# A transformer block with two cross attentions: the three closing iterations as one walk with its own order, a second set of buffers for one last stage, and context tables loaded once a batch

### What does this kernel compute?

```python
# x (4, 1024, 256), ctx_1024 (4, 154, 256), float32; 16 heads of 16
x = attention(ln32(x, ln1_s, ln1_b), ln32(x, ln1_s, ln1_b), Wq1, Wkv1, Wo1, bo1) + x   # self attention
x = attention(ln32(x, ln2_s, ln2_b), context, Wq2, Wkv2, Wo2, bo2) + x                 # cross attention
x = geglu_ff(ln32(x, ln3_s, ln3_b), Wff1, bff1, Wff2, bff2) + x
# geglu_ff: h = x @ Wff1 + bff1; lin, gelu = split(h); (lin * gelu * sigmoid(1.702 * gelu)) @ Wff2 + bff2
# second layer: one head of 256 over the same context
qp, kp, vp = q @ Wq.T + bq, k @ Wk.T + bk, v @ Wv.T + bv        # q = x, k = v = ctx_1024
x = softmax(qp @ kp.T) @ vp + q
```

### What was edited?

The iterations 21 to 23 are replaced by one walk, `walk_end`. It takes the steps of `m` (`mid` of chunk 15), `c` and `d` (`cross` of 14 and 15), `x`, `y` and `z` (`last` of 13, 14 and 15) in the order of one string, the same on all engines, and letters in it place the loads: `q` the q2 load for `d`, `i j k l` and `r s t u` the four DMA steps ahead of `y` and `z`. `last` of chunk 14 gets a second set of buffers, laid into those of self attention (vg, probs, ps_o, ps_max[1]), so that it can overlap the `last` of 13 and of 15. k2, v2, m3, m3_b and vp are loaded for the first chunk of each batch only; the waits are counted accordingly, m3 and vp with a semaphore of their own. The arithmetic and its amount are unchanged.

```diff
+END = NCH + ATT_LAG
+END_MID = NCH - 1
+END_CROSS = dict(c=NCH - 2, d=NCH - 1)
+END_LAST = dict(x=NCH - 3, y=NCH - 2, z=NCH - 1)
+END_LOADS = dict(q="d", i="y", j="y", k="y", l="y", r="z", s="z", t="z", u="z")
+END_ORDER = "mcxcccccxxccxccmxcmcxccxccccmmcccxccmxccmxxcmxccmcxxcccccxccxqxkxxixddxdddxdjddlxdxdddyydxdddyyxdddyzdddyyddddydddddyddddyyydryyyzystyzzzyyzyyzyuzzzzzzzzzzzzzyzzyyyzzzz"
+
+
+def in_end(o):
+
+    return o >= NCH - 3
+
+
+def last_set(o):
+
+    return int(o == NCH - 2)

...
+        vg_room = vg[:, :, :, :].rearrange("p g k n -> p (g k n)")
+        oT2s, den2s, x2s, xbs = [[x[:, :, :], vg_room[:, i * KD * CH:(i + 1) * KD * CH].rearrange("p (k s) -> p k s", k=KD)]
+                                 for i, x in enumerate((oT2, den2, x2, xb))]
+        hTs = [hT[:, :, :], probs[:, :, :, :].rearrange("p a g s -> p (a g) s")[:, 0:FM, :]]
+        oT2_rows_s = [oT2_rows, vg_room[:, 0:KD * CH].rearrange("p (i d) -> p i d", i=TT)]
+        p3s = [p3, pre_x[:, :, 0:CTX]]
+        p3Ts = [p3T, pre_yT[0:CT, :, :]]
...
-        last_banks = ([ps_last, ps_last], [ps_last, ps_max[0]])
+        ps_lasts = [ps_last, ps_o]
+        end_banks = [[ps_last, ps_max[0]], [ps_o, ps_max[1]]]
+
+        def last_banks(o):
+            return end_banks[last_set(o)] if in_end(o) else [ps_last, ps_last]
...
+        def walk_end(mid, cross, last, loads=lambda letter: None):
+
+
+            chains = {letter: cross(o) for letter, o in END_CROSS.items()}
+            chains.update({letter: last(o) for letter, o in END_LAST.items()})
+            chains["m"] = mid(END_MID, False)
+            for letter in END_ORDER:
+                if letter in END_LOADS:
+                    loads(letter)
+                else:
+                    next(chains[letter])
+            assert all(next(work, None) is None for work in chains.values())
...
-                sp.dma_start(k2[0:3 * DH, :, :], k2_s.rearrange("(e x) b n -> b x e n", e=H // KD)[b]
-                             ).then_inc(c_kv, 16)
+                if o % CPB == 0:
+                    sp.dma_start(k2[0:3 * DH, :, :], k2_s.rearrange("(e x) b n -> b x e n", e=H // KD)[b]
+                                 ).then_inc(c_kv, 16)
                 for i in range(3):
                     rows = slice((3 + i) * DH, (4 + i) * DH)
                     sp.dma_start(q2[rows, :, :], q2_s.rearrange(
                         "(o e d t) k s -> o t d e (k s)", o=NCH, e=H // KD, t=3)[o, STACK[0][i]]
                                  ).then_inc(c_q2stack, 16)
-                    sp.dma_start(k2[rows, :, :], k2_s.rearrange(
-                        "(e d t) b n -> b t d e n", e=H // KD, t=3)[b, STACK[1][i]]).then_inc(c_kv, 16)
+                    if o % CPB == 0:
+                        sp.dma_start(k2[rows, :, :], k2_s.rearrange(
+                            "(e d t) b n -> b t d e n", e=H // KD, t=3)[b, STACK[1][i]]).then_inc(c_kv, 16)
+                if o % CPB:
+                    return
                 sp.wait_ge(c_av, o * 4)
                 sp.dma_start(v2[:, :, :], v2_s.rearrange("(b a p) n -> b p a n", b=B, p=CT)[b]).then_inc(c_v2, 16)
...
             def load_last(o):
-                sp.wait_ge(c_s3, o)
-                load_sums(oT2, o2_rows(o), c_o2)
-                b = o // (S // CH)
-                sp.dma_start(m3_b[:, :], m_s[D:D + 1, :].rearrange("a (b n) -> b a n", b=B)[b]).then_inc(c_o2, 16)
-                sp.dma_start(m3[:, :, :], m_s[0:D, :].rearrange("(k p) (b n) -> b p k n", p=P, b=B)[b]).then_inc(c_o2, 16)
+                sp.wait_ge(c_ost, (o + 1) * 32)
+                if o != NCH - 2:
+                    sp.wait_ge(c_s3, min(o, NCH - 2))
+                load_sums(oT2s[last_set(o)], o2_rows(o), c_o2)
+                if o % CPB:
+                    return
+                b = o // CPB
+                sp.dma_start(m3_b[:, :], m_s[D:D + 1, :].rearrange("a (b n) -> b a n", b=B)[b]).then_inc(c_tab, 16)
+                sp.dma_start(m3[:, :, :], m_s[0:D, :].rearrange("(k p) (b n) -> b p k n", p=P, b=B)[b]).then_inc(c_tab, 16)

             def load_last_inv(o):
-                sp.wait_ge(c_s3, o)
+                if o != NCH - 2:
+                    sp.wait_ge(c_s3, min(o, NCH - 2))
                 sp.wait_ge(c_inv[1], (o + 1) * 16)
-                load_inv(den2, o2_rows(o), c_o2)
+                load_inv(den2s[last_set(o)], o2_rows(o), c_o2)
+                if o % CPB:
+                    return
                 sp.wait_ge(c_av3, o)
                 sp.dma_start(vp[:, :, :], vp_s.rearrange("(b a p) n -> b p a n", b=B, p=CT)[
-                    o // (S // CH)]).then_inc(c_o2, 16)
+                    o // CPB]).then_inc(c_tab, 16)

             def last(o):
                 for _ in range(LAST_STEPS - 1):
                     yield
                 sp.wait_ge(c_out, (o + 1) * 2)
                 sp.dma_start(out.rearrange("b s d -> (b s) d").rearrange(
-                    "(c i p) d -> c p i d", i=TT, p=P)[o], xb[:, :, :]).then_inc(c_outst, 16)
+                    "(c i p) d -> c p i d", i=TT, p=P)[o], xbs[last_set(o)]).then_inc(c_outst, 16)
...
+            def end_loads(letter):
+
+                if letter == "q":
+                    load_cross(END_CROSS["d"])
+                else:
+                    step = dict(i=load_last_den, j=store_last_inv, k=load_last, l=load_last_inv,
+                                r=load_last_den, s=store_last_inv, t=load_last, u=load_last_inv)[letter]
+                    step(END_LAST[END_LOADS[letter]])
+
             head()
             setup_work = setup()
-            run(body, range(MAX_LAG, NIT))
+            run(body, range(MAX_LAG, END))
+            store_o(NU - 1)
+            walk_end(mid, cross, last, end_loads)
             sp.wait_ge(c_outst, NCH * 16)
...
-                    pool.wait_ge(c_outst, o * 16)
-                    add_bias(xb, x1[u], bo2, c_xb[1])
+                    e = last_set(o)
+                    if e == 0:
+                        pool.wait_ge(c_outst, min(o, NCH - 2) * 16)
...
+                if o > NCH - 3:
+                    act.wait_ge(c_f1, o * FM)
+                nc.scalar.copy(y3[0][:, :, :], den2s[e]).then_inc(c_y3hi, 1)
+                yield
+                for m in range(FM):
+                    bank = last_banks(o)[m % 2]
+                    act.wait_ge(c_f1, o * FM + m + 1)
+                    act.wait_ge(c_h, o * FM + max(0 if not late else -1, m - 1))
...
+                dve.wait_ge(c_o2, (o + 1) * 64)
+                norm_o(1, oT2s[e], den2s[e])
...
+                dve.wait_ge(c_out, o * TT)
+                nc.vector.reciprocal(inv3[:, :], sum3[:, :]).then_inc(c_inv3, 1)
...
-                            pe.wait_ge(c_kv, (o + 1) * 64)
+                            pe.wait_ge(c_kv, (o // CPB + 1) * 64)
...
+                pe.wait_ge(c_on[1], o + 1)
+                if e == 0:
+                    pe.wait_ge(c_out, min(o, NCH - 2) * 2)
+                else:
+                    pe.wait_ge(g_o, NU)
+                project_rows(bank_, oT2s[e], wo2).then_inc(c_wo[1], 1)
...
+                for m in range(FM):
+                    if m > late:
+                        pe.wait_ge(c_h, o * FM + m - late)
+                    for part in range(2):
+                        cols_ = slice((part * FM + m) * P, (part * FM + m + 1) * P)
+                        terms = [(k, w, y) for k in range(KD) for w, y in ((0, 0), (0, 1), (1, 0))]
+                        for i, (k, w, y) in enumerate(terms):
+                            last = mm(last_banks(o)[m % 2][:, part * CH:(part + 1) * CH],
+                                      wff1[w][:, k, cols_], y3[y][:, k, :],
+                                      start=(i == 0), stop=(i == len(terms) - 1))
+                    last.then_inc(c_f1, 1)
+                    yield
+                pe.wait_ge(c_h, (o + 1) * FM)
...
+                pe.wait_ge(c_tab, (o // CPB + 1) * 48)
...
-            run(body, range(MAX_LAG, NIT))
+            run(body, range(MAX_LAG, END))
+            walk_end(mid_by(False), cross_by(True), last)
```

More of the change, by code:

```diff
@@ L886, in _ @@
             setup_work = setup()
-            run(body, range(MAX_LAG, NIT))
+            run(body, range(MAX_LAG, END))
+            walk_end(mid, cross, lambda o: last_by(1 - (o + LAST_LAG) % 2)(o))
         @block.scalar
@@ L1037, in cross_by @@
                 return cross
[L1039 to L1046, removed]
-                    yield
[L1048 to L1060, removed]
@@ new lines, in last @@
+            def last(o):
+                e, late = last_set(o), int(in_end(o))
+                bank_ = ps_lasts[e]
+                for _ in range(6):
+                    yield
+                act.wait_ge(c_T[1], o + 1)
+                affine(den2s[e], bank_, 2, c_y[1])
+                act.wait_ge(c_y[1], (o + 1) * 2)
+                if o > NCH - 3:
[6 more added lines that the diff above has]
+                    act.wait_ge(c_h, o * FM + max(0 if not late else -1, m - 1))
```

(147 more changed lines are left out.)

100 lines of the change are left out of this document (4 added, 96 removed).

### What did one profiled run look like?

One profiled execution on the slowest core, in us unless ns is written; L12 is line 12 of the kernel. 1 busy time (PEld: TensorE's weight loads), 2 busy tenths in 40 slices (PEclk: granted clock), 3 DMA queues, 4 the chain that ended last, 5 costly groups with the idle time before them and its releaser, 6 DMA issues.

```text
span 1923.7 us, 33872 instructions
## 1 busy us (share of the span) xinstructions
PE 1670.2 (87%) x12897; PEld 1054.0 (55%) x12897; DVE 1112.0 (58%) x2221; ACT 977.0 (51%) x2024; POOL 265.5 (14%) x344
## 2 busy tenths in 40 slices
PE   6798888898989999898989989897989899888666
PEld 5444444564647565564646565554656465556445
DVE  4557666657475665756576665756575756613312
ACT  3246656554555555554655555453555555553222
POOL 5211311201211021201211020101010100001000
PEclk9999989998999999998999999998999999998677
DMA  6903324345141414335141413336040404040310
GB/s 180 209 29 123 76 64 91 73 83 108 44 91 48 94 42 88 77 78 113 49 90 49 92 38 72 70 71 115 22 91 29 85 27 90 13 87 27 60 35 6
DMA packets 188880, 140.87 MB, mean 73 GB/s; under 512 B 41987, under 2 KB 179117, under 8 KB 188461
## 3 DMA queue, kind: packets, MB, share of 16 engines
q1 hardware_dynamic: 188653, 138.68, 32.8%
q10 hardware_dynamic: 64, 0.02, 0.0%
HBM read 90.40 MB, written 47.71 MB: 72 GB/s over the span
## 4 chain that ended last, share of the span: by engine, by line
PE 63%; DVE 19%; ACT 6%; DMA 5%; issue 5%; SPq 3%; ACTq 0%; POOL 0%; DVEq 0%; POOLq 0%
PE ps_last L1566 10%; PE ps_o L1649 9%; DVE mxh L1309 9%; PE ps_max L1622 8%; PE ps_last L1575 6%; PE ps_s L1637 6%; PE ps_pre L1434 4%; PE ps_cross L1538 3%; PE ps_pre L1442 3%; DMA qst<-parts_s 2%; DVE mx L1234 2%; PE ps_cross L1524 2%; PE ps_last L1442 2%; ACT probs L1026 1%; DVE hT L1268 1%
## 5 line engine op out<-in xcount | busy, mean ns | idle before, releaser
L1309 DVE TENSOR_REDUCE mxh<-ps_max 128x1 f32<-128x512 f32 x1024 | 668.1, 683 | 402.8 <-PE ps_max L1622 400.7
L1080 ACT ACTIVATE probs<-ps_s 128x512 f32<-128x512 f32 x1024 | 555.8, 598 | 341.8 <-PE ps_s L1637 336.8
L1622 PE MATMUL ps_max<-kst,qst 96*128 96x512 bf16 x1024 | 389.1, 397 | 96.0 <-DVE mxh L1309 66.3
L1637 PE MATMUL ps_s<-qst,kst 98*128 98x256 bf16 x2048 | 325.1, 282 | 1.2 <-ACT probs L1080 0.7
L1649 PE MATMUL ps_o<-probs,vg 128*17 128x256 f32 x4096 | 287.8, 398 | 6.4 <-ACT probs L1080 6.4
L1637 PEld LDWEIGHTS ps_s<-qst,kst 98*128 98x128 bf16 x2048 | 201.3, 100 | 94.7 <-issue 15.0
L1622 PEld LDWEIGHTS ps_max<-kst,qst 96*128 96x128 bf16 x1024 | 98.1, 98 | 239.6 <-DVE mxh L1309 161.8
L1026 ACT ACTIVATE probs<-ps_cross 77x512 f32<-77x512 f32 x224 | 133.2, 595 | 86.8 <-PE ps_cross L1524 86.8
L1566 PE MATMUL ps_last<-y_hi,wff_hi 128*128 128x256 f32 x464 | 147.5, 318 | 29.1 <-DVE hT L1268 17.9
L1649 PEld LDWEIGHTS ps_o<-probs,vg 128*17 128x17 f32 x4096 | 94.7, 99 | 140.0 <-issue 70.6
L1052 ACT ACTIVATE th<-ps_last,b_tanh 128x256 f32<-128x256 f32 x116 | 54.9, 473 | 166.7 <-PE ps_last L1566 166.4
(11 more groups left out here) (219 smaller groups left out, 1978.6 us busy)
## 6 DMA issues: line engine op xcount, KB each, us to landing
parts_s<-qk_parts SPq DMA_DIRECT2D x28, 384.0 KB, 3.1
o_s<-o_sb SPq DMA_DIRECT2D x64, 128.0 KB, 2.1
oT<-o_s SPq DMA_DIRECT2D x64, 128.0 KB
den<-o_s SPq DMA_DIRECT2D x64, 128.0 KB
o_s<-o_sb SPq DMA_DIRECT2D x32, 256.0 KB, 2.2
kst<-parts_s SPq DMA_DIRECT2D x16, 384.0 KB, 5.3
kst<-parts_s SPq DMA_DIRECT2D x48, 128.0 KB, 6.2
qst<-parts_s SPq DMA_DIRECT2D x64, 96.0 KB, 2.6
```

The lines of the kernel that those rows point to most:

```text
L1080: nc.scalar.activation(probs[:, step % PR, 2 * pair:2 * pair + 2, :].rearrange("p j q -> p (j q)"), ps_s[pair][:, :], ACT.Exp, scale=SCALE ...
L1309: nc.vector.tensor_reduce(mxh[:, i // 2, i % 2:i % 2 + 1], ps_max[i % 2][:, :], AX_X, ALU.max).then_inc(g_mx, 1)
L1622: mm(ps_max[i % 2][:, :], qst[0:ROWS, h, q * P:(q + 1) * P], kst[0:ROWS, h, k * 512:(k + 1) * 512], start=True, stop=True).then_inc(g_mt, 1)
L1637: last = mm(ps_s[pair][:, j * CH:(j + 1) * CH], kst[:, h, kt * P:(kt + 1) * P], qst[:, h, :], start=True, stop=True)
```

### How long did it take before?

| | |
|---|---|
| median of 3 runs | 1926.23 us (1922.43 to 1927.23) |
| the profiled execution: its own time | 1925.45 us |
| the profiled execution: span | 1923.7 us |
| busy, share of the span | PE 87%, DVE 58%, ACT 51%, POOL 14% |
| mean granted TensorE clock (1.0 is 2.4 GHz) | 0.94 |
| chain that ended last, by engine | PE 63%, DVE 19%, ACT 6%, DMA 5%, issue 5%, SPq 3% |

### What was expected?

TensorE, 87% busy, was taken to bound the part until self attention ends, and one chain through chunk 15 the closing 199 us. Terms -8, -8, -6, -5, +6 and -5 gave -26 us: 1900 us, 8 times in 10 between 1884 and 1916.

### What happened to the run time?

New time over old: 0.9718, so faster.

The changed kernel takes 1869.88 us (median of 4 runs, 1862.73 to 1875.89), the kernel before 1926.73 us in the same measurement: ratio 0.9718, 95% interval 0.9695 to 0.9742, or 57 us less, where 26 us were forecast. The profiled execution of the changed kernel is its fastest run (1862.73 us), so the two traces lie 62.8 us apart, 6 us more than the medians. The experiments were timed in two later measurements, in which the kernel before took 1923.34 us (13 runs, 1918.44 to 1929.86) and, beside the run with k2 alone, 1926.13 us (7 runs, 1920.46 to 1931.07); each ratio is taken against the runs of its own measurement.

A forecast was written before the change was run, and what follows sets the result against it.

The forecast's parts named there:

- The table loads: Whole kernel: 12 of 16 table loads fall away; with a better held TensorE clock, -5 us together.
- Cross attention of chunk 14: Start of the closing part, to 1782.4 us: most of chunk 13's woven-in feed forward half goes behind it, -8 us.
- the handover to 15: From cross attention of 14 to chunk 15's first score, 16.3 us: only q2 to load, issued ahead of the drain, -8 us.
- Cross attention of chunk 15: Closing part, 52 us to 1850.8 us beside a whole last stage: part of that moves behind it, -6 us.
- The handover to the last stage: From 1850.8 us to the normalisation at 1868.7 us: a second buffer set leaves only the trips through DRAM, -5 us.
- The last stage of 15: The final 55 us: it shares TensorE with what is left of chunk 14, +6 us.
- The clock in the closing part: A fuller TensorE should hold its clock better; together with the 12 of 16 table loads saved, -5 us.
- The rival, that steps waiting for loads hold the other chunk up: Closing walk: stalls eat 27 us of gains and cost 3 us at each of three handovers, about 1936 us; slower had 0.03.

### Why the direction was right and the size was half

**Main cause.** The time fell by 57 us, 1926.7 to 1869.9 us, where 26 us were forecast, and for two reasons. With the context tables loaded once a batch and nothing else changed, the kernel takes 1892.1 us (ratio 0.9844, 0.9819 to 0.9870, or 30 us). With the closing walk and the second buffer set alone, the tables loaded for each chunk up to it, it takes 1899.0 us (ratio 0.9887, 0.9852 to 0.9921, or 22 us). The ratios multiply to 0.9733; the whole change measured 0.9718. The two traces lie 36.8 us further apart than the forecast; 21.2 us of that come before self attention ends (26.2 us, where the forecast had 5 for loads and clock together), and 15.6 us in the closing part (36.6 us, where it had 21 without the clock).

**The table loads: the step that failed.** The forecast took TensorE, 87% busy, as the bound until self attention ends, and gave the saved loads and a better clock together 5 us. Self attention ended 26.2 us sooner (1724.4 to 1698.2 us), 23.2 us sooner with the tables alone. The share of 87% is a mean over iterations, and it hid four iteration starts at which TensorE stood still for 2.75, 2.85, 3.81 and 4.49 us for the q and k stacks. The loads of q2, k2 and v2 (13 issues with those of qst) leave in one burst ahead of each iteration, and where a batch begins, at three of the four waits, kst and vg join it. Even at the later starts without such a wait the qst stacks landed only 0.6 to 1.5 us ahead of their use; at the longest wait the load took 12.0 us, where the changed kernel's takes 8.7 us and is issued 2.3 us sooner besides. With k2 alone taken out of 12 of 16 bursts (462 KB each), the 4.49 us wait was 0.62 us, self attention ended at 1702.9 us, and the time was 1900.8 us. With all loads kept and the cross attention's put behind the stacks, all four waits stayed, now for k2, and the time was 1920.7 us: what counts is how much stands in the burst ahead of one common deadline, not which load goes first. Whether the bytes or the time of the issues weigh more was not separated.

**Each wait is paid again through the clock.** After the 4.49 us wait, the granted clock was 0.50 (1.2 GHz) from 1311 to 1319 us, with TensorE busy for 7.91 of 8.00 us. The four waits sum to 13.9 us, but the four chunks around them were 20.1 us longer than in the changed kernel. Over self attention the time at half clock fell from 109 to 65 us. The Trainium skill, "TensorE: Matmul & The Clock Gate", section "HAM oscillation — how this bites in real kernels", describes a matmul loop whose waits for DMA bring the clock down, so that the next tile starts at half rate; the rows behind the 4.49 us wait agree. There was a clue before the change was made: the page of the kernel before has a PEclk of 8 in four single slices of the middle, three of which hold one of the waits, and TensorE's timeline there names the DMA.

**Cross attention of chunk 14, forecast -8 us, and the handover to 15, forecast -8 us.** Measured -11.6 and -7.1 us. The mechanism was right: feed forward work of chunk 13 goes behind the cross attention, and only q2 is left to load. In the whole change the first score of 15 starts 55.4 us after self attention instead of 74.2 us; the tables alone bring 7.9 us of these 18.8 us, 4.0 of them in the first stretch, where the forecast had put nothing for them: there TensorE waited 4.62 us for a normalisation that waited for the load of vp.

**Cross attention of chunk 15, forecast -6 us.** Measured -12.0 us (52.2 to 40.2 us). The mechanism was right, and the term was sized at half. The time at half clock within this stretch fell from 22.2 to 10.2 us, which the forecast had left to another term. With one set of buffers it takes 47.0 us from first score to last value matmul against 39.8 us with two, at a granted clock of 0.75 against 0.87.

**The handover to the last stage, forecast -5 us.** Measured -3.8 us (17.9 to 14.1 us), and 24.9 us with one set of buffers in the new order, so that the wait for a free set was rightly named. But more than the trips of the denominators and the output through DRAM is left: chunk 15's denominators are back at 1798.6 us and VectorE inverts them at 1801.1 us, behind steps of chunk 14's feed forward that stand ahead in the string.

**The last stage of 15, forecast +6 us for sharing TensorE with chunk 14.** Measured 52.9 us, where four traces with the old iterations have 52.9 to 55.5 us, so it did not grow, and a gain is not shown either. It holds 212 matmuls instead of 168, and 11.8 us at half clock instead of 31.1. That the better clock paid for the sharing is what these numbers suggest; no run holds the clock fixed.

**The clock in the closing part, forecast as a part of -5 us.** This is the term that was mis-sized here. Time at half clock fell from 99 to 39 us. The same number of matmuls was busy for 124.0 us instead of 136.1 us, 12 us less, which goes with the clock; the other 24.5 us are idle time of TensorE (63.2 to 38.7 us).

**The second buffer set.** Without it, and with all of chunk 13, then 14, then 15, the closing part takes 183.4 us and the kernel 1886.0 us, against 162.7 us and 1869.9 us with it. Tables once a batch with the old iterations take 191.1 us and 1892.1 us. So the new order by itself brings 7.7 us of closing time in the traces, and 6 us by the medians, which is within the noise; together with a second set it brings 28.4 us in the traces and 22 us by the medians.

**The rival, that steps waiting for loads hold the other chunk up and end it at 1936 us,** did not come about: TensorE's longest wait in the closing walk is 2.4 us. The one hold of this kind that the trace shows goes the other way, the 2.5 us that chunk 15's denominators wait behind chunk 14.

**What stays open.** The closing walk with the tables loaded per chunk up to it took 173.4 us against 162.7 us in the changed kernel, with 63 and 39 us at half clock. Runs of the changed kernel differ by 13 us among themselves (1862.7 to 1875.9), and the longest has the lowest mean clock (0.957, the shortest 0.967). Of the 10.7 us, 2.7 are a longer wait of TensorE behind a load; how much of the other 8 are the loads and how much is this variation was not tried.

### What carries over to other kernels?

A load that is repeated although its data do not change is not free because the engine is busy on average: look for the moments at which several loads share one deadline, see there how long before its use each one lands, and take loads out of that burst; here another order only moved the wait. Price a TensorE wait as the wait plus what the half-clock stretch behind it costs: here 20.1 us for 13.9 us of waits. At the end of a pipeline give the stage that drains a second set of buffers, so that a neighbour's independent matmuls fill its pauses; reordering without it was worth 6 us here, within the noise, and with it 22 us.

### What did the hardware show that was not expected?

- A load of 96 KB landed 2.6 us after its issue in the median, 7.4 to 8.7 us in the usual burst ahead of an iteration and 12.0 us in one with 1040 KB more. With 462 KB taken out of that last one (9.7 us to landing) TensorE's wait fell from 4.49 to 0.62 us.
- Four waits of TensorE of 13.9 us in sum made the chunks around them 20.1 us longer; behind the longest the granted clock was 0.50 although TensorE was busy for 7.91 of 8.00 us.
- A stretch with 35% more matmuls (264 against 196) was 6 us shorter, at a granted clock of 0.89 against 0.69.
- The same kernel's time goes with its mean granted clock: the kernel before took 1918.4 us at 0.950 and 1931.1 us at 0.937, the changed one 1862.7 us at 0.967 and 1875.9 us at 0.957.
